# Layer 0 attention: products in groups of two units, and matmuls of 64 columns side by side

## The chip, the cores and the metric

One core of a Trainium2 chip runs the kernel. TensorE does matmuls, VectorE and ScalarE read their results out of PSUM, GpSimd works on SBUF alone, SyncE issues the DMAs. The metric is the device time of one execution in microseconds; the kernel before took 3059.29 us in the median of three runs (3054.16 to 3062.78).

## The reference, cut to what matters

The program has two layers, each an attention and a gated mixture of experts. The change is in the attention of layer 0 alone: 4 sequences of 1024 tokens, 16 query heads, 4 key/value heads of 64 columns. Keys are cut into 16 chunks of 64, and each chunk has a softmax of its own:

```python
scores = jnp.einsum('bhqd,bhckd->bhcqk', q, kc) * scale
w = jax.nn.softmax(scores.astype(jnp.float32), axis=-1).astype(q.dtype)
chunk_out = jnp.einsum('bhcqk,bhckd->bhcqd', w, vc)
sum_w = w.sum(axis=-1, keepdims=True)
combined = (chunk_out * sum_w).sum(axis=2)
total = sum_w.sum(axis=2)
out = combined / (total + 1e-09)
```

## The kernel before, in words

The attention is cut into 128 slots (`SLOTS`). A slot `h` is one head for one half of a sequence, 512 queries against 1024 keys; two slots that follow each other are two heads of the same half and make a pair. The order of all work is written out by hand: every engine runs one loop over `h` and works its instructions off strictly in that order, with semaphores between the engines. In turn `h` each engine has parts of several slots in hand.

What is done for a slot, in the order in which it passes through:

- `queries` (L1117 to L1126, once for a pair, in even turns): 128 columns of queries for two heads into PSUM bank 7. ScalarE copies them out (`whole_queries`, L503 to L510), makes the fp16 leading part in two copies on the two halves of the partitions (`q_leading`, L512 to L520), and GpSimd makes the rest (`q_rest`).
- `scores` (L1128 to L1139): a tile of 128 queries against 1024 keys into banks 0 and 1. Both matmuls take the leading parts only, 64 rows each, one on either half of the array's rows: the first 512 keys from `kst[0:D]`, the others from a copy `far_keys[D:P]`. Four tiles make a slot. There is one place for a tile's scores, so tile `t` waits until VectorE has taken the maxima of the tile before it (`s_max`).
- `maxima` (VectorE, L787 to L793): for each query and chunk the negative maximum, over the 1024 columns.
- `turn_maxima` (L1141 to L1149): a transpose of the maxima into bank 7. It waits until bank 7 is free (`bank_free`: the queries copied, a shared key or value used up). ScalarE's `max_rows` copies them behind the queries' rest.
- `turned_scores` (L1151 to L1163): eight units of 128 keys against 512 queries, two matmuls with 128 rows and columns each, into banks 2 and 3 in turn. Unit `u` waits until the exponent of unit `u - 2` is out (`e_ready`). ScalarE's `exps` follow.
- GpSimd adds the eight units up (`sum_units`); `sum_chunks` (L1165 to L1176) adds over the 64 rows of a chunk, four fp32 matmuls of 32 columns side by side; VectorE's `invert` takes the reciprocal; `spread_inverse` (L1178 to L1185) spreads it over the rows; VectorE's `normalize` multiplies, two units at a time, in place.
- `products` (L1187 to L1198): for a pair and a unit, two fp32 matmuls of 64 columns side by side, one for each head, into bank 4. `quarter` (L1200 to L1204) puts one unit in each of four places of a turn. ScalarE's `output` (L559 to L564) reads the sum, and `project_output` (L1206 to L1216, in odd turns) projects it.
- `project_shared` (L1101 to L1114, in some odd turns): keys or values of a later group. For a key ScalarE copies the leading part to `kst` and `kst2` and, for the far half, to `far_keys` (`copy_shared`, L541 to L557); VectorE subtracts it to leave the low part in `kst[D:P]` (`keys_rest`, L777 to L785).

ScalarE's order in a turn: exponent 0, `max_rows` of slot h + 1, exponent 1, `q_leading` of h + 3, exponents 2 to 5, `output` (even turns), exponent 6, `whole_queries` (even turns), `copy_shared`, exponent 7. VectorE's: maxima 0 of slot h + 2, normalize, maxima 1, invert, normalize, maxima 2, (a step of the convolution in some turns), normalize, maxima 3, `keys_rest`, normalize. TensorE's is in the loop at L1223 and is quoted below.

## Time and profile before

| | us |
|---|---|
| median of three runs | 3059.29 |
| the profiled execution, its own time | 3056.32 |
| its span, first to last instruction | 3054.5 |

| engine | busy us | share of the span |
|---|---|---|
| TensorE (matmuls) | 2800.0 | 92% |
| VectorE | 2228.9 | 73% |
| ScalarE | 1801.6 | 59% |
| GpSimd | 1339.6 | 44% |

A matmul's busy time in the profile runs from its start to a modelled end, which lies beyond the start of the next matmul when they follow without a gap; so starts are compared with starts. PE is TensorE's matmuls and PEld its loads of weights, DVE is VectorE, ACT is ScalarE, POOL is GpSimd. A row of a timeline has the start and the length in us, the engine, the line, the operation, what it writes and reads, its shape and how many instructions the row holds; in brackets the idle time before it and what ended it.

### The profile page before, as it was taken

To read this page: it belongs to the slowest core of one execution; us is meant where nothing else is said; L and a number is where in the kernel's file an instruction comes from. 1 tells how busy PE (TensorE), PEld (TensorE's weight loads), DVE (VectorE), ACT (ScalarE), POOL (GpSimd) and SP (SyncE) were. 2 spreads that over 40 slices of the span, in tenths; PEclk is the share of its full clock that TensorE was granted. 3 is DMA by queue.
4 is the path that set the end of the run, shared out by engine and by line. 5 is a ranking of instruction groups with operands and counts; after the bars stand their busy time and mean duration, and the time that the engine had idled before them with its cause. 6 is when DMAs were issued, how large, how long until landed. Compare 5 with 4: busy or idle time off the path is not lost.

```text
span 3054.5 us, 52922 instructions
## 1 busy us (share of the span) xinstructions
PE 2800.0 (92%) x17488; PEld 1433.7 (47%) x17488; DVE 2228.9 (73%) x3234; ACT 1801.6 (59%) x3510; POOL 1339.6 (44%) x1186
## 2 busy tenths in 40 slices
PE   5879999999999999999999976999979989899898
PEld 3523333333333333333333334777747746667567
DVE  5068887888878888878888865888857557466475
ACT  4356566666566665666666634888855445445454
POOL 1067787777877777877778850000010000000000
PEclk9889999999999999999999985999989999999899
DMA  3000000000000000000000001000000000000000
GB/s 87 1 1 1 1 1 1 1 1 1 1 1 1 1 1 1 1 1 1 1 1 1 1 8 55 1 0 0 0 1 1 1 7 0 7 0 0 7 0 7
DMA packets 25276, 15.42 MB, mean 5 GB/s; under 512 B 7821, under 2 KB 23201, under 8 KB 25121
## 3 DMA queue, kind: packets, MB, share of 16 engines
q1 hardware_dynamic: 25120, 13.43, 1.7%
q8 instruction: 88, 1.44, 0.2%
q14 instruction: 68, 0.55, 0.1%
HBM read 11.33 MB, written 2.10 MB: 4 GB/s over the span
## 4 chain that ended last, share of the span: by engine, by line
PE 77%; DVE 15%; issue 5%; ACT 2%; POOL 0%; DVEq 0%; POOLq 0%; ACTq 0%
PE ps L1196 13%; PE ps L1161 8%; PE ps L1426 7%; PE ps L1162 6%; PE ps L1138 4%; PE ps L1184 4%; DVE big L806 4%; PE ps L1358 3%; DVE negm L792 3%; DVE negm L957 2%; PE ps L1367 2%; PE ps L1213 2%; PE ps L1320 2%; PE ps L1322 2%; PE ps L1321 2%
## 5 line engine op out<-in xcount | busy, mean ns | idle before, releaser
L409 POOL TENSOR_TENSOR att_t<-att_t,big 128x512 f32<-128x512 f32 x768 | 983.7, 1281 | 132.2 <-ACT big L539 62.5
L539 ACT ACTIVATE big<-ps 128x512 f32<-128x512 f32 x1024 | 596.6, 596 | 529.8 <-PE ps L1162 523.1
L792 DVE TENSOR_REDUCE negm<-ps 128x16 f32<-128x1024 f32 x512 | 623.2, 1217 | 141.5 <-PE ps L1139 135.1
L806 DVE TENSOR_TENSOR big<-big,ps 128x1024 f32<-128x1024 f32 x512 | 613.7, 1200 | 27.8 <-PE ps L1184 27.0
L1196 PE MATMUL ps<-big 128*64 128x512 f32 x2048 | 556.3, 623 | 0.7 <-ACT big L564 0.7
L1161 PE MATMUL ps<-qhi,kst 128*128 128x512 f16 x1024 | 398.5, 389 | 0.1
L1162 PE MATMUL ps<-q,kst 128*128 128x512 f16 x1024 | 390.6, 381 | 0.0
L654 ACT ACTIVATE big<-ps 128x512 f32<-128x512 f32 (+3 forms) x384 | 168.1, 489 | 250.9 <-PE ps L1397 188.6
L1426 PEld LDWEIGHTS ps<-vbd,big 128*128 128x128 f32 x2304 | 285.3, 193 | 41.6 <-issue 29.0
L436 POOL COPY wq_dup<-wt 128x64 f32 (+1 forms) x32 | 7.6, 236 | 676.8 <-PE ps L1358 676.7
L1426 PE MATMUL ps<-vbd,big 128*128 (+1 forms) x2304 | 295.9, 275 | 0.0
L1161 PEld LDWEIGHTS ps<-qhi,kst 128*128 128x128 f16 x1024 | 98.8, 96 | 359.4 <-issue 219.6
L409 POOL TENSOR_TENSOR att_t<-big 128x512 f32<-128x512 f32 x128 | 165.2, 1291 | 218.9 <-ACT big L539 218.1
L1138 PE MATMUL ps<-kst,qhi 64*128 64x512 f16 x512 | 200.9, 392 | 57.8 <-DVE negm L792 56.0
L957 DVE TENSOR_REDUCE negm<-ps 128x1 f32<-128x128 f32 (+7 forms) x256 | 191.8, 749 | 45.5 <-PE ps L1370 42.9
L1138 PEld LDWEIGHTS ps<-kst,qhi 64*128 64x128 f16 x512 | 47.4, 93 | 362.2 <-issue 265.2
L1139 PE MATMUL ps<-big,qhi 64*128 64x512 f16 x512 | 201.3, 393 | 0.0
L397 POOL TENSOR_TENSOR q<-big,qhi 64x512 f16<-64x512 f32 x128 | 147.2, 1150 | 111.1 <-ACT qhi L520 111.1
L427 POOL MEMSET kst<- 64x2048 f16 x1 | 2.3, 2283 | 423.1 <-DVE big L917 423.1
L1196 PEld LDWEIGHTS ps<-big 128*64 128x64 f32 x2048 | 102.6, 135 | 172.3 <-issue 169.1
L800 DVE RECIPROCAL zinv<-ps 128x128 f32<-128x128 f32 x128 | 122.2, 955 | 79.8 <-PE ps L1174 75.2
L1320 PE MATMUL ps<-vbd,big 128*128 128x128 f16 x1024 | 178.1, 219 | 1.2 <-DVE big L901 1.1
(211 smaller groups left out, 5077.6 us busy)
## 6 DMA issues: line engine op xcount, KB each, us to landing
x_sb<-in_L_attn_hidden_states SPq DMA_DIRECT2D x4, 512.0 KB, 6.2
big<-in_L_ffn_W SPq DMA_DIRECT2D x8, 256.0 KB
big<-in_L_ffn_w SPq DMA_DIRECT2D x1, 2048.0 KB, 8.3
out_x<-x_sb SPq DMA_DIRECT2D x4, 512.0 KB, 3.2
big<-in_L_attn_Wqkv SPq DMA_DIRECT2D x1, 768.0 KB, 7.6
big<-in_L_attn_w_q SPq DMA_DIRECT2D x1, 512.0 KB, 7.3
big<-in_L_attn_w_o SPq DMA_DIRECT2D x1, 512.0 KB, 5.4
vcur<-in_positions SPq DMA_DIRECT2D x2, 256.0 KB, 3.9
```

Of the source, the lines that this page charges most:

```text
L409: last = nc.gpsimd.tensor_tensor(w, e[:, 0] if u == 1 else w, e[:, u], ALU.add)
L539: nc.scalar.activation(weights_of(h)[:, u, :], ps[:, 2 + u % 2, :], ACT.Exp).then_inc(e_ready, 1)
L792: nc.vector.tensor_reduce(negm[h % 2][:, t, 0:16], s_ps.rearrange("p (u c r) -> p c u r", u=U, c=NCH), mybir.AxisListType.XY, ALU.max, neg ...
L806: nc.vector.tensor_tensor(e, e, ps[:, 5, :].unsqueeze(1).to_broadcast([P, 2, BANK]), ALU.mult).then_inc(p_ready, 1)
L957: nc.vector.tensor_reduce(negm1[:, t % HALF, :], s_ps[:, 0:(t + 1) * P], AX, ALU.max, negate=True).then_inc(s1_max, 1)
L1138: nc.tensor.matmul(ps[:, 0, :], qhi[i][0:D, tile], kst[0:D, g, 0:BANK], start=True, stop=True)
L1139: nc.tensor.matmul(ps[:, 1, :], qhi[i][D:P, tile], far_keys[D:P, g, :], start=True, stop=True).then_inc(s_psum, 1)
L1161: nc.tensor.matmul(dst, kst[:, g, u * P:(u + 1) * P], qhi[i][:, cols], start=True, stop=False)
L1162: nc.tensor.matmul(dst, kst2[:, g, u * P:(u + 1) * P], q2[i][:, cols], start=False, stop=True).then_inc(st_psum, 1)
L1196: last = nc.tensor.matmul(ps[m * D:(m + 1) * D, 4, :], V[:, g, u, :], weights_of(2 * k + m)[:, u, :], start=(u == 0), stop=(u == U - 1))
L1320: nc.tensor.matmul(dst, hi, w_hi, start=(f == 0), stop=False)
L1426: last = nc.tensor.matmul(ps[:, 4 + t % 2, 0:D + 1], big1[:, half, blk, bass.ds(t % HALF * P, P)], v1[:, bass.ds(h, 1), blk, :].rearrange( ...
```

## The change

Products go in two places of a turn instead of four, two units in each: in odd turns `h` units 0 to 3 of the pair of slots h - 3 and h - 2, in even turns units 4 to 7 of the pair h - 4 and h - 3. Scores are no longer two matmuls of 64 rows with leading parts only; each bank is written by two matmuls with 128 rows and 64 columns, so that leading and low parts of the keys meet the doubled queries, and `far_keys` with its copy goes. Turned scores, queries and chunk sums are each split into matmuls of 64 columns; for the chunk sums two matmuls that share an output are added up, with a table that has zeros on both sides (96 columns). In TensorE's order scores 1 now stand before the products, the output projection behind turned scores 3, and scores 0 of slot h + 3 before the queries and the shared projection. On VectorE the normalize of units 6 and 7 comes before the inverse.

```diff
--- before.py
+++ after.py
@@ -77,7 +77,7 @@
         ident_f16 = sb("ident_f16", [P, P], F16)
         negm = [sb(f"negm_{i}", [P, HALF, 32]) for i in range(2)]
         mhl = sb("mhl", [P, HALF, 32], F16)
-        chunk_rows = sb("chunk_rows", [P, 32])
+        chunk_rows = sb("chunk_rows", [P, 96])
         row_chunks = sb("row_chunks", [P, 4, P])
         zinv = sb("zinv", [P, P])
         att_t = [sb(f"att_t{i}", [P, 8, P]) for i in range(2)]
@@ -216,7 +216,6 @@
         fourth_region = flat2[:, 0:T * BANK].rearrange("p (u q) -> p u q", q=BANK)
         V = flat2[:, T * BANK:T * BANK + NKV * T * D].rearrange("p (g u d) -> p g u d", g=NKV, d=D)
         outs = flat2[:, 12 * BANK:14 * BANK].rearrange("p (a q) -> p a q", a=2)
-        far_keys = flat2[:, 14 * BANK:16 * BANK].bitcast(F16).rearrange("p (g k) -> p g k", g=NKV)
         q_whole = flat2[:, 14 * BANK:16 * BANK].rearrange("p (a q) -> p a q", a=2)
 
         hmids = [w.rearrange("p (f t) -> p f t", f=F0 // P) for w in (spare, flat2[:, 0:F0 // P * S])]
@@ -547,8 +546,6 @@
                     if b:
                         act.wait_ge(st_psum, ((b - 1) * 2 * NH + NH + 4 * g + 4) * U)
                     nc.scalar.copy(kst[:, g, cols], ps[:, 7, :])
-                    if i:
-                        nc.scalar.copy(far_keys[D:P, g, :], ps[D:P, 7, :])
                     nc.scalar.copy(kst2[0:D, g, cols], ps[0:D, 7, :]).then_inc(k_hi, 1)
                 else:
                     act.wait_ge(v_psum, b * NKV + g + 1)
@@ -699,9 +696,10 @@
             do(nc.vector.tensor_copy(ident_h[:], ident[:]))
             do(nc.vector.tensor_reduce(row_chunk[:], ident[:].rearrange("p (s c) -> p c s", c=16), AX, ALU.add))
             nc.vector.tensor_copy(ident_f16[:], ident[:])
+            do(nc.vector.memset(chunk_rows[:], 0.0))
             for i in range(2):
-                nc.vector.tensor_reduce(chunk_rows[:, i * 16:(i + 1) * 16], ident[:].rearrange("p (c r) -> p c r", c=16), AX,
-                                        ALU.add)
+                nc.vector.tensor_reduce(chunk_rows[:, 32 + i * 16:48 + i * 16], ident[:].rearrange("p (c r) -> p c r", c=16),
+                                        AX, ALU.add)
             for j in range(4):
                 last = nc.vector.tensor_copy(row_chunks[:, j, :].rearrange("p (c r) -> p c r", c=16),
                                              wide(ident[:, 32 * j:32 * j + 16], P // 16))
@@ -826,10 +824,10 @@
                     normalize(h - 2, 2)
                 if more:
                     maxima(h + 2, 1)
+                if later:
+                    normalize(h - 2, 3)
                 if late:
                     invert(h - 1)
-                if later:
-                    normalize(h - 2, 3)
                 if more:
                     maxima(h + 2, 2)
                 if h % 2 and pair_left(h) is not None and pair_left(h) % (NH // 2) == NH // 2 - 1:
@@ -1121,9 +1119,10 @@
                 bank_free(h)
                 bank_turned(h)
                 pe.wait_ge(conv_ready, b + 1)
-                nc.tensor.matmul(ps[:, 7, :], wt[:, col["q"] + head * D:col["q"] + (head + 2) * D],
-                                 hcurs[b % 2][:, half * BANK:(half + 1) * BANK], start=True,
-                                 stop=True).then_inc(q_psum, 1)
+                for m in range(2):
+                    last = nc.tensor.matmul(ps[m * D:(m + 1) * D, 7, :], wt[:, col["q"] + (head + m) * D:col["q"] + (head + m + 1) * D],
+                                            hcurs[b % 2][:, half * BANK:(half + 1) * BANK], start=True, stop=True)
+                last.then_inc(q_psum, 1)
 
             def scores(h, t):
 
@@ -1134,9 +1133,12 @@
                     pe.wait_ge(k_ready, (b * NKV + g + 1) * W1B)
                 if h or t:
                     pe.wait_ge(s_max, h * HALF + t)
-                tile = slice(cols.start + t * P, cols.start + (t + 1) * P)
-                nc.tensor.matmul(ps[:, 0, :], qhi[i][0:D, tile], kst[0:D, g, 0:BANK], start=True, stop=True)
-                nc.tensor.matmul(ps[:, 1, :], qhi[i][D:P, tile], far_keys[D:P, g, :], start=True, stop=True).then_inc(s_psum, 1)
+                for c in range(W1B):
+                    for m in range(2):
+                        tile = slice(cols.start + t * P + m * D, cols.start + t * P + (m + 1) * D)
+                        last = nc.tensor.matmul(ps[m * D:(m + 1) * D, c, :], qhi[i][:, tile],
+                                                kst[:, g, c * BANK:(c + 1) * BANK], start=True, stop=True)
+                last.then_inc(s_psum, 1)
 
             def turn_maxima(h):
 
@@ -1157,10 +1159,12 @@
                     pe.wait_ge(q_ready, h + 1)
                 if h * U + u >= 2:
                     pe.wait_ge(e_ready, h * U + u - 1)
-                dst = ps[:, 2 + u % 2, :]
-                nc.tensor.matmul(dst, kst[:, g, u * P:(u + 1) * P], qhi[i][:, cols], start=True, stop=False)
-                nc.tensor.matmul(dst, kst2[:, g, u * P:(u + 1) * P], q2[i][:, cols], start=False,
-                                 stop=True).then_inc(st_psum, 1)
+                for lhs, rhs in ((kst, qhi[i]), (kst2, q2[i])):
+                    for m in range(2):
+                        keys = slice(u * P + m * D, u * P + (m + 1) * D)
+                        last = nc.tensor.matmul(ps[m * D:(m + 1) * D, 2 + u % 2, :], lhs[:, g, keys], rhs[:, cols],
+                                                start=(lhs is kst), stop=(lhs is kst2))
+                last.then_inc(st_psum, 1)
 
             def sum_chunks(h):
 
@@ -1170,9 +1174,11 @@
                 bank_free(h + 1)
                 if h + 2 < SLOTS:
                     pe.wait_ge(mt_ready, h + 3)
-                for j in range(4):
-                    last = nc.tensor.matmul(ps[32 * j:32 * j + 32, 7, P:2 * P], chunk_rows[:], sums[h % 2][:, j * P:(j + 1) * P],
-                                            start=True, stop=True)
+                for i in range(2):
+                    for m in range(2):
+                        j = 2 * m + i
+                        last = nc.tensor.matmul(ps[m * D:(m + 1) * D, 7, P:2 * P], chunk_rows[:, 32 - 32 * i:96 - 32 * i],
+                                                sums[h % 2][:, j * P:(j + 1) * P], start=(i == 0), stop=(i == 1))
                 last.then_inc(z_psum, 1)
 
             def spread_inverse(h):
@@ -1184,24 +1190,22 @@
                     last = nc.tensor.matmul(ps[:, 5, j * P:(j + 1) * P], row_chunks[:, j, :], zinv[:], start=True, stop=True)
                 last.then_inc(zb_psum, 1)
 
-            def products(k, u):
-
+            def products(h, i):
+
+                k, first = (h - 3) // 2 if h % 2 else (h - 4) // 2, (0 if h % 2 else 4) + 2 * i
+                if not 0 <= k < SLOTS // 2:
+                    return
                 b, head, g, half = head_of(2 * k)
-                if u == 0:
-                    pe.wait_ge(v_ready, b * NKV + g + 1)
-                    if k:
-                        pe.wait_ge(o_ready, k)
-                pe.wait_ge(p_ready, (2 * k + 1) * 4 + u // 2 + 1)
-                for m in range(2):
-                    last = nc.tensor.matmul(ps[m * D:(m + 1) * D, 4, :], V[:, g, u, :], weights_of(2 * k + m)[:, u, :],
-                                            start=(u == 0), stop=(u == U - 1))
-                last.then_inc(pv_psum, 1)
-
-            def quarter(h, q):
-
-                k, u = (h // 2 - 2, 5 + q) if h % 2 == 0 and q < 3 else (h // 2 - 1, 0 if h % 2 == 0 else 1 + q)
-                if 0 <= k < SLOTS // 2:
-                    products(k, u)
+                for u in range(first, first + 2):
+                    if u == 0:
+                        pe.wait_ge(v_ready, b * NKV + g + 1)
+                        if k:
+                            pe.wait_ge(o_ready, k)
+                    pe.wait_ge(p_ready, (2 * k + 1) * 4 + u // 2 + 1)
+                    for m in range(2):
+                        last = nc.tensor.matmul(ps[m * D:(m + 1) * D, 4, :], V[:, g, u, :], weights_of(2 * k + m)[:, u, :],
+                                                start=(u == 0), stop=(u == U - 1))
+                    last.then_inc(pv_psum, 1)
 
             def project_output(k):
 
@@ -1226,41 +1230,39 @@
                     turned_scores(h, 0)
                 if 0 <= h + 1 < SLOTS:
                     turn_maxima(h + 1)
-                quarter(h, 0)
                 if more:
                     scores(h + 2, 1)
+                products(h, 0)
                 if here:
                     turned_scores(h, 1)
-                if h % 2 and pair_left(h) is not None:
-                    project_output(pair_left(h))
-                if here:
                     turned_scores(h, 2)
                 if late:
                     sum_chunks(h - 1)
-                quarter(h, 1)
                 if more:
                     scores(h + 2, 2)
                 if here:
                     turned_scores(h, 3)
+                if h % 2 and pair_left(h) is not None:
+                    project_output(pair_left(h))
+                if here:
                     turned_scores(h, 4)
                 if late:
                     spread_inverse(h - 1)
+                if here:
+                    turned_scores(h, 5)
                 if more:
                     scores(h + 2, 3)
-                if here:
-                    turned_scores(h, 5)
-                quarter(h, 2)
+                products(h, 1)
                 if here:
                     turned_scores(h, 6)
+                if 0 <= h + 3 < SLOTS:
+                    scores(h + 3, 0)
                 if pair_asked(h) is not None:
                     queries(h)
                 if shared_of(h) is not None:
                     project_shared(h)
-                if 0 <= h + 3 < SLOTS:
-                    scores(h + 3, 0)
                 if here:
                     turned_scores(h, 7)
-                quarter(h, 3)
 
 
             norm_pe(1)
```

## Rows read from the trace of the kernel before

**Rows 1.** The page: engines, and shares of the chain of waits.

```profile
PE 2800.0 (92%) x17488; PEld 1433.7 (47%) x17488; DVE 2228.9 (73%) x3234; ACT 1801.6 (59%) x3510; POOL 1339.6 (44%) x1186
...
PE 77%; DVE 15%; issue 5%; ACT 2%; POOL 0%; DVEq 0%; POOLq 0%; ACTq 0%
```

**Rows 2.** Busy time by stretch: PE, PEld, DVE, ACT, POOL (instructions), granted clock, DMA, GB/s.

```profile
359.88:363.29 3.41, 3.41 (x9) 0.56 (x8) 3.14 (x3) 0.60 (x1) 2.56 (x3) 0.50 0.02 5
771.00:774.00 3.00, 0.85 (x5) 0.18 (x4) 3.00 (x4) 1.44 (x3) 2.71 (x3) 1.00 0.00 0
300.00:1000.00 700.00, 668.62 (x3492) 243.31 (x3487) 578.98 (x515) 439.26 (x881) 548.51 (x437) 1.00 0.00 1
```

**Rows 3.** Timeline of TensorE over an even and an odd slot.

```profile
1732.89 0.27 PE L1149 MATMUL ps<-ident,negm 128*128 128x128 f32 x1
...
1741.45 1.02 PE L1124 MATMUL ps<-hcur_odd,wt 128*128 128x512 f32 x2
...
1744.71 0.27 PE L1149 MATMUL ps<-ident,negm 128*128 128x128 f32 x1
1744.91 1.08 PE L1196 MATMUL ps<-big 128*64 128x512 f32 x4
1745.93 0.39 PE L1138 MATMUL ps<-kst,qhi 64*128 64x512 f16 x1
...
1746.25 0.39 PE L1161 MATMUL ps<-qhi,kst 128*128 128x512 f16 x1
...
1746.69 1.05 PE L1213 MATMUL ps<-wt,big 128*128 128x128 f32 x8
1747.58 0.38 PE L1161 MATMUL ps<-qhi,kst 128*128 128x512 f16 x1
...
1748.11 0.43 PE L1174 MATMUL ps<-att_t,chunk_rows 128*32 128x128 f32 x8
1748.46 1.08 PE L1196 MATMUL ps<-big 128*64 128x512 f32 x4
...
1756.77 0.27 PE L1149 MATMUL ps<-ident,negm 128*128 128x128 f32 x1
```

**Rows 4.** Timeline of one product unit: weights, then the second round's.

```profile
1752.70 0.20 PEld L1196 LDWEIGHTS ps<-big 128*64 128x64 f32 x4 [0.42 <-issue]
...
1752.76 0.14 PEld L1196 LDWEIGHTS ps<-big 128*64 128x64 f32 x2
...
1753.18 0.60 PE L1196 MATMUL ps<-big 128*64 128x512 f32 x2
```

**Rows 5.** Timeline of ScalarE and TensorE: query copy, turned scores 1, exponent 2.

```profile
1743.11 0.59 ACT L510 ACTIVATE big<-ps 64x512 f32<-64x512 f32 x1
...
1758.53 0.38 PE L1162 MATMUL ps<-q,kst 128*128 128x512 f16 x1
...
1760.69 0.60 ACT L539 ACTIVATE big<-ps 128x512 f32<-128x512 f32 x1
```

**Rows 6.** Timeline around one key projection, all engines.

```profile
1015.57 1.02 PE L1108 MATMUL ps<-vcur,wk_dup 128*128 128x512 f32 x2
...
1017.22 0.58 ACT L551 CAST big<-ps 64x512 f16<-64x512 f32 x1
...
1018.42 0.69 DVE L784 TENSOR_TENSOR kst<-ps,kst 64x512 f16<-64x512 f32 x1 [2.71 <-ACT kst L552]
...
1019.27 0.30 PE L1149 MATMUL ps<-ident,negm 128*128 128x128 f32 x1 [0.27 <-DVE kst L784]
...
1020.29 1.22 DVE L792 TENSOR_REDUCE negm<-ps 128x16 f32<-128x1024 f32 x1
...
1021.56 0.39 PE L1138 MATMUL ps<-kst,qhi 64*128 64x512 f16 x1 [0.99 <-DVE negm L792]
```

**Rows 7.** Line L784 from 200 to 1775 us: lengths in ns (least, median, most).

```profile
L784 DVE TENSOR_TENSOR kst<-ps,kst x26: 694/695/696, 243.3 to 1511.3; 64x512 f16<-64x512 f32 x26
```

**Rows 8.** Timeline of VectorE: a convolution step.

```profile
1180.30 3.22 DVE L773 SCALAR_TENSOR_TENSOR hcur_odd<-xnt,conv_wg,hcur_odd 128x1024 f32<-128x1024 f32 x1
```

## The prediction

> **What bounds the kernel now.** I read the page's engine shares and its chain of waits first: TensorE is busy for 92% of the span and holds 77% of the chain, VectorE 15% [rows 1]. The change touches only the layer-0 attention, so I then read the table by stretches: from 300 to 1000 us TensorE is busy 668.6 of 700 us at full clock, VectorE 579, GpSimd 549, ScalarE 439 [rows 2]. Next came the timeline of TensorE over two slots without keys or values, one with queries (even) and one with an output projection (odd). They take 1744.71 - 1732.89 = 11.82 and 1756.77 - 1744.71 = 12.06 us [rows 3], and one instruction follows the other with hardly a gap. So in these slots the order of TensorE's own queue is the bound, and what counts is the sum of what stands in that queue, plus any wait that the new order opens.
>
> Part of that sum is no arithmetic. A pair of score matmuls (512 columns each, on two halves of the rows) starts at 1745.93 and the turned scores behind it at 1746.25, so 0.32 us, while two turned matmuls behind each other take 0.44 (1746.25 to 1746.69), 0.215 each [rows 3]. The missing 0.10 is the array running empty before it is divided differently. A unit of products (fp32, two rounds) takes 1.02 from start to the next start [rows 3]: second weights 0.06 behind the first, second round 0.42 behind those weights [rows 4], so 0.06 + 2 x 0.427 + 0.10. The weights of the second round are thus hidden, those of the first one after a change of division are not: 0.06 for 64 columns, about 0.11 for 128 columns of fp32 (an estimate, twice 0.06), 0.01 for 128 columns of fp16.
>
> **What the new order costs without waits.** Everything in a slot now uses 64-column divisions except the transpose of the maxima, the spread of the inverses, the output projection and the shared projections. Fifteen changes of division in each slot become four (even) or six (odd). Leaving and re-entering costs 0.10 + 0.11 and 0.10 + 0.06, together about 0.35 us per excursion (0.20 and 0.15). Against this, scores no longer split the rows: with 128 rows a tile needs two rounds of 0.215 instead of one, four tiles, +0.86 us a slot. The chunk sums took about 0.21 of arithmetic in their 0.35 [rows 3] and now need four rounds of 0.107. Per slot:
> turned scores 8 x 0.43 = 3.45; scores 4 x 0.43 = 1.72; products 4 units x 0.855 = 3.42; chunk sums 0.43; transpose 0.11 + 0.35; spread 0.89 (as the eight equal matmuls of the projection, 1746.69 to 1747.58 [rows 3]) + 0.35. That is 10.72. An even slot adds queries 0.855 = 11.58; an odd one the projection 0.89 + 0.35 = 11.96. Together 23.54 against 23.88 now: the ledger alone gives back only 0.34 us in two slots. The swap on VectorE (normalize before invert) belongs here: the spread now waits for the inverse alone, and I count no stall at it.
>
> I take the 64-column fp16 rounds at 0.215. No row shows one, but the fp32 products run two such halves at once with the weights hidden [rows 4]; if the halves ran one after the other, each of the 24 rounds would add 0.215.
>
> **The waits that open.** Products were filler: one unit stood in four places of a slot. Now two units stand in two places, and three results are asked for sooner than ScalarE or VectorE can give them.
>
> (a) Turned scores 4 need exponent 2, which on ScalarE stands behind exponent 1 and both copies of the leading queries. From the second matmul of turned scores 1 (1758.53) to the end of that exponent (1760.69 + 0.60) takes 2.76 [rows 5], then 0.03 and weights 0.06: 2.85. In an even slot TensorE now has between them 0.215 + turned scores 2 (0.43), sums 0.43, scores 0.43, turned scores 3 (0.43) = 1.94. Wait 0.91; the product unit and the divisions that hid it are gone. In an odd slot the projection (1.24) stands there and hides it. Behind the wait stand spread, scores 3 and the second products, and so VectorE's next normalize.
>
> (b) The transpose at the head of an odd slot uses the bank of the queries and waits until ScalarE has copied them. Query matmul 1741.45 [rows 3] to the end of the second copy, 1743.11 + 0.59 = 1743.70 [rows 5], is 2.25, and 0.05 to the reaction. TensorE arrives after queries 0.855, turned 7 and turned 0 (0.86) and the drain 0.10, at 1.81. Wait 0.49. Until now scores 0 and a unit of products (1.02) came between.
>
> (c) Scores 1 of an even slot need maximum 0: scores 0 started, 0.215 to the second round, 0.39 for it [rows 6], 0.04, maximum 1.22 [rows 6], 0.05 = 1.92. TensorE arrives after scores 0, turned 7, turned 0 (1.29) and the transpose with its drains and weights (0.42) = 1.71. Wait 0.21. In odd slots the queries before it cover this.
>
> Two slots: 23.54 + 0.91 + 0.49 + 0.21 = 25.15, against 23.88, +1.27. Of the 64 pairs two are incomplete at the ends: 62 x 1.27 = +79 us.
>
> (d) Keys. 26 key projections lie between 200 and 1775 us [rows 7], all at the end of odd slots. VectorE stands at the key's low half until ScalarE has copied the key: 2.71 us idle in the one shown, then low half, a normalize and maximum 0 [rows 6]. From the key's matmul (1015.57) to the end of the low half (1018.42 + 0.69) is 3.54, to the end of maximum 0 (1020.29 + 1.22) is 5.94. This key had three copies; the one at 1017.22 goes (0.59 with its spacing). So new: low half ready at 2.95, the transpose at about 3.1, maximum 0 at 5.35, scores 1 at 5.46. TensorE is now there much sooner: key 0.855, 0.15, turned 7 and 0 (0.86), 0.21 = 2.08 for the transpose, 2.35 for scores 1, since scores 0 moved ahead of the key and the products behind scores 1. Waits of 1.0 and 2.1, together 3.11, less 0.21 already counted: 2.90; and 0.35 for the excursion. Today the two waits are 0.27 and 0.99 behind the modelled ends [rows 6], about 1.4 with the tail of a matmul, 0.6 less for keys with two copies: mean 1.1. Each key costs 2.90 + 0.35 - 1.1 = 2.15 more: 26 x 2.15 = +56. The fifteen value projections hold no such chain, 0.35 each: +5.
>
> (e) The convolution steps on VectorE (3.22 for the one shown [rows 8]) get up to 1.2 us of VectorE's new idle time in front of the spread: 9 steps, 0 to -11, taken at -5. The memset of the larger table lies in the preparation, beside the loads: nothing. GpSimd, 549 of 700 us busy [rows 2], has the same work and longer slots for it: nothing.
>
> (f) The clock. In 359.88 to 363.29 the granted clock was 0.50, the 1.2 GHz level, behind a TensorE idle of over 2 us; in 771 to 774 TensorE was busy 0.85 us in 3 and kept 1.00 [rows 2]. The two waits of a key, 1.0 and 2.1 us with one transpose between, are of this kind. If the clock falls for 3.4 us, 1.7 are lost: 26 x 1.7 = 44 if always, none if never. I take half, +22.
>
> Sum: 3056.3 + 79 + 56 + 5 - 5 + 22 = 3213 us for this execution; the profiled one lies 3 us under the median of the three runs, so 3215 for a median.
>
> Here a rule of the skill speaks against the change. The Trainium skill, TensorEngine Tiling (Array Packing), Restrictions and Gotchas, says that dividing by columns excludes the fast weight load. The traces agree that there is a price, 0.06 against 0.01 us, and show it hidden in the second round of products. If it stayed open in all rounds the sum would be that of the second rival.
>
> **The rivals.** First, the other side: the ledger decides, and the waits find cover. Place: the queue of TensorE in each slot; price: -0.34 a pair, -21; keys and values 41 x 0.35 = +14, convolutions -5: 3044. It decides if (a), (b) and (c) together stay under 0.34 us in two slots. For it speaks that no such wait stands in rows 3; against it that each is a fixed chain on an engine working in order. 6%.
> Second, weights of 64 columns open in every fp16 round: 24 x 0.06 = 1.4 a slot, of which the waits cover about a third: 128 x 1.0 = +128, 3340. Rows 4 speak against it. 7%.
> Third, the key waits stay as they are (VectorE catches up) and the clock holds: 3056 + 79 + 14 - 5 = 3144. For it: VectorE is idle a fifth of the time. Against: it stands at the low half in order. 15%.
> Fourth, the clock falls at every key, for one or two such stretches: 3191 + 44 to 3191 + 88, about 3257. 12%.
> Fifth, the halves don't run side by side: 24 x 0.215 x 128 = +660, over 3700. 2%.
> My forecast: 58%.
>
> **Numbers.** Likeliest 3215; its own range 3165 to 3250. The range of 8 in 10 takes in the third and fourth: 3110 to 3285. About 0.3% (9 us) is what a measurement tells from no change. The first rival splits into faster 5% and same 3%; some mixture of small waits at the edge of the third adds 1% to each; slower 90%.
>
> **What would show it.** Even slots of about 12.5 and odd ones of 12.65 without keys, between transposes; in even slots a gap of 0.9 before turned scores 4, released by ScalarE; 0.5 before the transpose of odd slots, released by the query copy; in key slots 1.0 and 2.1, released by VectorE; no drain between scores, products and turned scores. Pairs of slots at 23.5 would make me wrong by the waits; score tiles under 0.43 or fp16 rounds over 0.22, by the ledger.

## The result, and the profile after

The changed kernel takes 3204.7 us, median of four runs (3199.6 to 3206.1), against 3058.5 (3054.2 to 3062.8) for the kernel before: 1.0475 times as long, interval 1.0456 to 1.0494. The forecast was 3215, range 3110 to 3285. The profiled execution took 3199.57 us against 3056.32, so the traces have 143.3 us to explain.

The page of the changed kernel, its busy rows (columns as [rows 1]) and its chain by engine:

```profile
PE 2835.1 (89%) x20688; PEld 1634.9 (51%) x20688; DVE 2225.4 (70%) x3235; ACT 1775.7 (56%) x3494; POOL 1344.8 (42%) x1186
...
PE 76%; DVE 11%; ACT 7%; issue 6%; POOL 0%; DVEq 0%; ACTq 0%; POOLq 0%
```

Against [rows 1] TensorE's share of the span falls from 92% to 89%, and in the chain ScalarE now stands with 7% instead of 2%, while VectorE falls from 15% to 11%. A chain in which a second engine gains while the first one's busy share falls is what new waits look like.

Where the time lies is told by the first and the last transpose of the attention, here the group of that line in each trace (count, least, median and largest ns, first and last start); first the kernel before:

```profile
L1149 PE MATMUL ps<-ident,negm x128: 272/273/447, 161.0 to 1779.3; 128*128 128x128 f32 x128
```

then the changed kernel:

```profile
L1151 PE MATMUL ps<-ident,negm x128: 299/300/448, 164.3 to 1929.9; 128*128 128x128 f32 x128
```

The 127 slots between them took 1618.3 us before and 1765.6 now, 147.3 more. All of the loss is there.

TensorE's waits of the changed kernel from 200 to 1900 us (what waited, for whom; us in total, times, longest):

```profile
PE ps L1139 <- DVE negm L790: 55.0, 28, 2.0
PE ps L1165 <- ACT big L538: 41.1, 61, 0.7
PE ps L1151 <- ACT big L509: 37.3, 61, 0.8
PE ps L1151 <- DVE kst L782: 26.6, 27, 1.0
PE ps L1180 <- POOL att_t L408: 0.6, 3, 0.2
```

Four waits carry nearly all of it. Two come once in each pair of slots (61 times): turned scores for an exponent (wait a) and the transpose for the query copy (wait b). Two come once at each key: the transpose for the low half of the key, 1.0, and scores 1 for maximum 0, 2.0 (step d).

One pair of slots without keys, on TensorE's timeline (start, length, engine, line, operation, count, and in brackets the idle time before it and its releaser). It answers to [rows 3]:

```profile
1843.84 0.30 PE L1151 MATMUL ps<-ident,negm 128*128 128x128 f32 x1 [0.53 <-ACT big L509]
1844.07 0.62 PE L1139 MATMUL ps<-kst,qhi 128*64 128x512 f16 x4
...
1855.22 0.41 PE L1165 MATMUL ps<-qhi,kst 128*64 128x512 f16 x2
...
1855.77 0.33 PE L1151 MATMUL ps<-ident,negm 128*128 128x128 f32 x1
1856.19 0.62 PE L1139 MATMUL ps<-kst,qhi 128*64 128x512 f16 x4
...
1858.36 0.38 PE L1165 MATMUL ps<-qhi,kst 128*64 128x512 f16 x2
1858.58 0.38 PE L1165 MATMUL ps<-q,kst 128*64 128x512 f16 x2
...
1860.09 0.38 PE L1165 MATMUL ps<-qhi,kst 128*64 128x512 f16 x2
...
1861.40 0.41 PE L1165 MATMUL ps<-qhi,kst 128*64 128x512 f16 x2 [0.71 <-ACT big L538]
...
1867.80 0.38 PE L1165 MATMUL ps<-qhi,kst 128*64 128x512 f16 x2
...
1868.93 0.30 PE L1151 MATMUL ps<-ident,negm 128*128 128x128 f32 x1 [0.53 <-ACT big L509]
```

Read the starts, not the idle times: the ends of matmuls are modelled. Turned scores that follow each other without a wait are 0.43 apart. Turned 4 starts 1861.40 - 1860.09 = 1.31 behind turned 3, so 0.88 late (a). The transpose stands 0.55 behind the turned scores before it where nothing is late (1855.22 to 1855.77), and 1.13 in the other case (1867.80 to 1868.93): 0.58 late (b). Scores 1 start 0.23 behind the transpose in the first slot and 0.42 in the second: 0.19 late (c). The pair is 11.93 + 13.16 = 25.09 us, of which 1.65 are waits and 23.44 the sum of the instructions.

### The profile page after: what moved, and what is told of

It reads as the page before. It is cut to its first block, busy times and chain, and to the rows that moved or that the text cites. A ratio compares the mean times of both kernels' runs of the same rounds, so it can differ in the third digit from the quotient of the medians.

```text
span 3197.8 us, 59307 instructions
## 1 busy us (share of the span) xinstructions
PE 2835.1 (89%) x20688; PEld 1634.9 (51%) x20688; DVE 2225.4 (70%) x3235; ACT 1775.7 (56%) x3494; POOL 1344.8 (42%) x1186
## 4 chain that ended last, share of the span: by engine, by line
PE 76%; DVE 11%; ACT 7%; issue 6%; POOL 0%; DVEq 0%; ACTq 0%; POOLq 0%
PE ps L1206 14%; PE ps L1165 10%; PE ps L1139 7%; PE ps L1428 6%; PE ps L1190 4%; PE ps L1360 3%; DVE negm L790 2%; DVE negm L955 2%; PE ps L1369 2%; PE ps L1217 2%; PE ps L1123 2%; PE ps L1322 2%; PE ps L1324 2%; PE ps L1323 2%; PE ps L1394 2%
## 5 line engine op out<-in xcount | busy, mean ns | idle before, releaser
L538 ACT ACTIVATE big<-ps 128x512 f32<-128x512 f32 x1024 | 584.2, 596 | 570.0 <-PE ps L1165 565.4
L1206 PE MATMUL ps<-big 128*64 128x512 f32 x2048 | 510.5, 622 | 0.7 <-ACT big L561 0.7
L1165 PE MATMUL ps<-qhi,kst 128*64 128x512 f16 x2048 | 402.9, 390 | 42.9 <-ACT big L538 42.8
L1165 PE MATMUL ps<-q,kst 128*64 128x512 f16 x2048 | 395.1, 382 | 0.0
L1139 PE MATMUL ps<-kst,qhi 128*64 128x512 f16 x2048 | 323.5, 397 | 70.6 <-DVE negm L790 66.0
L1206 PEld LDWEIGHTS ps<-big 128*64 128x64 f32 x2048 | 151.6, 145 | 214.7 <-issue 137.5
L1165 PEld LDWEIGHTS ps<-qhi,kst 128*64 128x64 f16 x2048 | 116.9, 110 | 266.6 <-ACT big L538 111.3
L396 POOL TENSOR_TENSOR q<-big,qhi 64x512 f16<-64x512 f32 x128 | 157.9, 1233 | 113.6 <-ACT qhi L519 113.6
L1165 PEld LDWEIGHTS ps<-q,kst 128*64 128x64 f16 x2048 | 117.4, 111 | 140.7 <-issue 101.9
L1139 PEld LDWEIGHTS ps<-kst,qhi 128*64 128x64 f16 x2048 | 104.9, 111 | 149.8 <-DVE negm L790 75.3
```

The lines of the kernel that those rows point to most:

```text
L396: nc.gpsimd.tensor_tensor(q2[i][0:D, cols], q_whole[0:D, h % 2], qhi[i][0:D, cols], ALU.subtract).then_inc(q_ready, 1)
L538: nc.scalar.activation(weights_of(h)[:, u, :], ps[:, 2 + u % 2, :], ACT.Exp).then_inc(e_ready, 1)
L1139: last = nc.tensor.matmul(ps[m * D:(m + 1) * D, c, :], qhi[i][:, tile], kst[:, g, c * BANK:(c + 1) * BANK], start=True, stop=True)
L1165: last = nc.tensor.matmul(ps[m * D:(m + 1) * D, 2 + u % 2, :], lhs[:, g, keys], rhs[:, cols], start=(lhs is kst), stop=(lhs is kst2))
L1206: last = nc.tensor.matmul(ps[m * D:(m + 1) * D, 4, :], V[:, g, u, :], weights_of(2 * k + m)[:, u, :], start=(u == 0), stop=(u == U - 1))
```

## The experiments

Each kernel was timed in three rounds on the same chip as the kernel before. Ratios are to the kernel before (medians 3053.6 to 3054.9 there) with their 95% interval. Differences from the changed kernel are differences of medians from different rounds, in which the kernel before was 4 to 5 us apart. A "pair" is two slots without keys or values, as above.

The theory: the new order takes the filler out of three short chains, and the matmuls themselves cost about what they did. The rival: the new shapes are what costs. The first three kernels divide the change. VectorE's changed order (normalize before the inverse) counts as part of the new order; no kernel has it alone.

**Products back in their four places** (the new shapes and the rest of the new order stay):

```diff
-                products(h, 0)
...
-                products(h, 1)
+                quarter(h, 0)
...
+                quarter(h, 3)
```

> The changed kernel with one thing undone: products go back to one unit in each of four places of a turn (behind the transpose of the maxima, behind the chunk sums, behind scores 3, behind turned scores 7); 64-column matmuls, scores before queries and the rest stay. Theory of the waits (the loss is what the new places uncover): a pair of plain slots falls from 25.09 to about 23.6 us, which is the sum of TensorE's queue, so 62 x 1.5 = -92; at each of 26 keys the wait falls from 3.1 to about 1.4, -39; the clock falls at few keys, -36: 3030 to 3060 us, no slower than before. Rival, that the 64-column form itself costs (doubled score rounds, drains that stay): the pair stays over 24.5 and the time over 3150.

Measured: 3118.4 us, 1.0205 [1.0188, 1.0222]: between the two expectations. Pairs took 12.34 + 12.03 = 24.37. The waits (a) and (b) are gone, but a new one has come, TensorE's largest from 200 to 1900 us:

```profile
PE ps L1139 <- DVE negm L790: 86.7, 150, 3.2
```

Scores 0 now wait about 0.43 for maximum 3 in every slot, since the change put them ahead of the queries and only a unit of products and turned 6 stand before them. 24.37 - 2 x 0.43 = 23.51: the ledger of the prediction, 23.54, holds, and I had overlooked a chain that the two-unit groups happen to cover.

**The new order alone** (all matmuls in their old shapes, order and grouping of the change):

```diff
-                for c in range(W1B):
-                    for m in range(2):
...
+                nc.tensor.matmul(ps[:, 0, :], qhi[i][0:D, tile], kst[0:D, g, 0:BANK], start=True, stop=True)
+                nc.tensor.matmul(ps[:, 1, :], qhi[i][D:P, tile], far_keys[D:P, g, :], start=True, stop=True).then_inc(s_psum, 1)
```

> The other half alone: the new order and the products in two places, VectorE's swap too, but scores, turned scores, queries and chunk sums in their old shapes (scores on two halves of the rows, with far_keys). Theory of the waits: the queue's sum is lower still, about 22.3 us a pair (no doubled scores, fewer divisions for products), but the three waits stay, 0.96 + 0.58 + 0.3, so about 24.1 a pair against 23.9 before; keys wait about 3 us as in the changed kernel and the clock falls there: 3120 to 3160 us. Rival, that the 64-column form is the loss: under 3080.

Measured: 3175.9 us, 1.040 [1.0383, 1.0418], 121 us: 16 us above the expected range and far from the rival. The order alone gives over four fifths of the loss. Its trace shows which parts. Between its transposes a pair takes 11.34 + 13.09 = 24.43 us, 0.55 more than before, and the 26 pairs with keys take 145 us more than as many plain ones, just as in the changed kernel (56 in the kernel before). So the loss at the keys, with that of the clock, needs the order only. Of the 1.21 us that a pair lost, the other 0.66 come with the new shapes, which in the old order (next) add 0.21.

**The new shapes alone** (64 columns side by side, but the order, the four places and VectorE's order of before):

```diff
-                if 0 <= h + 3 < SLOTS:
-                    scores(h + 3, 0)
...
+                quarter(h, 2)
...
+                if 0 <= h + 3 < SLOTS:
+                    scores(h + 3, 0)
```

> The kernel before with the new shapes alone (scores, turned scores, queries and chunk sums in 64 columns, far_keys gone); order, the four places of the products and VectorE's order as before. Theory of the waits: the queue's sum in the new shapes is 23.54 us a pair (x1 shows 24.37 with two waits of 0.43 before scores 0, so 23.51 without), and the old order leaves no long wait: a pair of 23.5 to 23.7 against 23.9 before, a key 0.25 dearer for its change of division: 3035 to 3065 us, no change that matters. Rival, that the new shapes themselves cost what x1 lost (3118): 3090 or more.

Measured: 3058.3 us, 1.0015 [1.0006, 1.0025]: no difference that counts. In the old order the shapes don't cost; they don't give their 0.34 a pair either. Pairs took 12.45 + 11.64 = 24.09, 0.55 over the ledger. Most of it stands at one place of its TensorE timeline:

```profile
1753.50 0.38 PE L1165 MATMUL ps<-q,kst 128*64 128x512 f16 x2
1754.15 0.62 PE L1139 MATMUL ps<-kst,qhi 128*64 128x512 f16 x4 [0.27 <-DVE negm L790]
```

Two such rounds are 0.22 apart, here 0.65 lie between the starts: the scores wait 0.43 for a maximum. Taking drains out of the queue brings TensorE sooner to results that come when they came before.

The next three work on single waits of the changed kernel.

**The leading queries one exponent later** (ScalarE's copies of the leading queries behind exponent 2):

```diff
+                if here:
+                    exps(h, range(2, 3))
...
-                    exps(h, range(2, 6))
+                    exps(h, range(3, 6))
```

> The changed kernel with ScalarE's two copies of the leading queries moved from in front of exponent 2 to behind it. Theory: the wait of turned scores 4 in even slots (0.91 us in the sum) goes, 62 x 0.91 = -56, so about 3148; even slots 12.25 instead of 13.16 between transposes. Rival: another wait stands right behind it (GpSimd's rest of the queries, the exponents 3 to 5, which now come after the copies) and takes it up: less than 20 us gained, over 3185.

Measured: 3164.6 us, 1.0363 [1.0346, 1.0381], 40 us below the changed kernel where 56 were expected. A pair fell from 25.09 to 24.18, by just the 0.91 that (a) was priced at; the rest was given back where VectorE adds the gated output of the attention to x (`add_gated`). That is done in seven slots of this stretch; the four without values went from 11.93 to 13.21. The addition itself became longer, here its group (least, median and largest ns) in the changed kernel and in this one:

```profile
L814 DVE TENSOR_TENSOR x_sb<-x_sb,vbd x7: 704/706/716, 438.7 to 1800.3; 128x512 f32<-128x512 f32 x7
```

```profile
L816 DVE TENSOR_TENSOR x_sb<-x_sb,vbd x7: 2796/2799/2804, 430.0 to 1761.1; 128x512 f32<-128x512 f32 x7
```

**First products ahead of the transpose** (in front of the transpose and scores 1 instead of behind them):

```diff
+                products(h, 0)
...
-                products(h, 0)
```

> The changed kernel with the first two product units moved ahead of the transpose of the maxima and of scores 1; no division is added. Theory: the waits for the query copy (0.49) and for maximum 0 (0.21) are covered, -43 with 62 pairs, exponent 1 comes 0.1 later behind the turned maxima, +6; at the keys the wait before the transpose (1.0) goes and that before scores 1 falls to about 1.4 in all, -39; the clock falls at few keys, -36: about 3090. Rival: the later transpose delays the copies of the maxima so that turned scores 0 or the chunk sums wait instead: over 3145. If the clock goes on falling at the keys: about 3125.

Measured: 3132.0 us, 1.0244 [1.0226, 1.0262], 73 below the changed kernel, where about 115 were expected. (b) and (c) are gone and a key costs 2.5 us instead of 4.1; the clock fell 4 times in the attention against 24, and at no key: three of the four stand beside convolution steps. A pair fell only from 25.09 to 24.72. Given back: 0.18 a slot around the chunk sums and scores 2, and the slots with convolution steps and gated additions, which had become free and cost again (below).

**Both.**

> x4 and x3 together: the changed kernel with the first products ahead of the transpose, and the copies of the leading queries behind exponent 2. Theory: the waits are separate and add: a pair 24.72 - 0.81 = 23.9, from 3132 to 3075 to 3100 us. Rival: they share a cause and the gain is under 20 us.

Measured: 3122.2 us, 1.0221 [1.0198, 1.0243], only 10 below the one before; the rival was right. Pairs fell from 24.72 to 24.46 and not to 23.9. The row of wait (a) with the products first, 200 to 1860 us:

```profile
PE ps L1165 <- ACT big L538: 28.0, 62, 0.6
```

and its successor, 200 to 1900 us, when the exponent comes earlier too (the code stands two lines lower in this kernel, so turned scores are L1167):

```profile
PE ps L1192 <- DVE zinv L800: 32.7, 63, 1.1
...
PE ps L1167 <- ACT big L538: 0.8, 2, 0.4
```

The wait was taken away and stands 0.5 us further down the queue, at the spread, which now waits for the inverse. An item that nobody is late for any more shows the next one behind it.

**The shared projection early** (keys and values projected behind scores 3, their copies ahead of exponent 6; all else as changed). It tests step (d) and the clock together:

```diff
+                if shared_of(h) is not None:
+                    copy_shared(h)
...
-                if shared_of(h) is not None:
-                    copy_shared(h)
...
+                if shared_of(h) is not None:
+                    project_shared(h)
...
-                if shared_of(h) is not None:
-                    project_shared(h)
```

> The changed kernel with the shared projection (keys, values) moved from behind scores 0 to behind scores 3, ahead of the second products, and its copies on ScalarE from behind to ahead of exponent 6. Theory of the keys: the key is now copied while TensorE works on 1.7 us of products, the wait before the transpose (1.0) goes, that before scores 1 falls from 2.1 to about 0.6, and with no long idle the clock stays up: a key costs about 1.6 instead of 4.1 us more than a plain pair, plus 1.65 at each of the 23 falls of the clock that the changed kernel shows: 26 x 2.5 + 38 = 103, so about 3100 us. If the falls of the clock do not come from the idle at the keys: about 3140. Rival: the chain over ScalarE and VectorE is only moved, not hidden: over 3170.

Measured: 3097.8 us, 1.0141 [1.0124, 1.0158], 107 below the changed kernel. Its waits from 200 to 1900 us, and its stretch from 300 to 1000 us (columns as [rows 2]):

```profile
PE ps L1165 <- ACT big L538: 43.9, 65, 0.7
PE ps L1151 <- ACT big L509: 37.3, 61, 0.7
...
PE ps L1139 <- DVE negm L790: 9.0, 27, 1.1
```

```profile
300.00:1000.00 700.00, 659.61 (x4749) 319.01 (x4745) 563.21 (x503) 421.42 (x855) 539.15 (x428) 1.00 0.00 1
```

Waits (a) and (b) stand as they were, the row of the key's low half is gone, and the maximum's fell from 55.0 to 9.0. A key costs 1.5 us over a plain pair instead of 4.1, and behind 200 us the clock fell nowhere in the attention. So the falls hang on these waits. Not all of the 107 us undoes the loss: a key cost 2.15 in the kernel before, and 26 x (2.15 - 1.5), some 17 us, are gained beyond it. That leaves about 90 of 146, three fifths of the loss, for the two waits of a key and the clock behind them.

The last four look for a version that beats both.

**Four places, moved** (one unit ahead of the transpose, behind the sums, behind scores 3 and behind turned 6):

```diff
+                quarter(h, 0)
...
+                quarter(h, 3)
```

> x1 with two of its four product places moved: the first from behind the transpose to ahead of it, the last from behind turned scores 7 to ahead of scores 0, so that a unit stands wherever a result is late (query copy, exponent 2, maximum 3, maximum 0). Theory: the pair falls from 24.37 to the sum of the queue, 23.55, which is the floor of this form; keys wait about 2.3 us instead of 1.4, since one unit less lies between the key and scores 1: 3070 to 3110 us. Rival: the pair stays over 24, then the queue's sum in 64 columns is larger than I worked out.

Measured: 3140.3 us, 1.0282 [1.026, 1.030]: a miss. The wait at scores 0 was covered, but the chunk sums came to wait. They use bank 7 beside the turned maxima and so need ScalarE's copies of those (`max_rows`), and the transpose now comes a unit of products later. GpSimd's last addition, ScalarE's copies and the sums' load of weights in one slot:

```profile
1834.12 1.27 POOL L408 TENSOR_TENSOR att_t<-att_t,big 128x512 f32<-128x512 f32 x1 [0.72 <-ACT big L538]
1834.55 1.10 ACT L529 ACTIVATE q<-ps 32x128 f16<-32x128 f32 x4
1835.77 0.45 PEld L1180 LDWEIGHTS ps<-att_t,chunk_rows 128*64 128x64 f32 x8 [0.67 <-POOL att_t L408]
```

The bracket names GpSimd, but that addition had ended at 1835.39; the copies end at 1835.65, 0.12 ahead of the load. In this pair the sums start 0.82 behind the turned scores before them (1834.98 to 1835.80) where 0.43 is free of waits, and a unit of products 0.91 (1828.90 to 1829.82), also where 0.43 is free. That unit opens the next pair in bank 4 and starts 0.10 behind the end of ScalarE's `output`, 1829.72. Pairs took 24.51, and the clock fell 11 times in the attention.

**Everything in 64 columns** (transpose, spread, output and shared projections too, so that the array is never divided anew; moved places and early shared projection):

```diff
-                    last = nc.tensor.matmul(ps[:, 5, j * P:(j + 1) * P], row_chunks[:, j, :], zinv[:], start=True, stop=True)
+                    for m in range(2):
+                        last = nc.tensor.matmul(ps[m * D:(m + 1) * D, 5, j * P:(j + 1) * P], row_chunks[:, j, m * D:(m + 1) * D], zinv[:],
+                                                start=True, stop=True)
```

> x6 with the rest of the slot in 64 columns too (transpose of the maxima as a product with the identity, spread, output projection, keys, values), so that no change of division is left, and with the shared projection moved up behind scores 3 and its copies on ScalarE ahead of exponent 6. Theory: the queue's sum is 3.45 + 1.72 + 3.42 + 0.43 + 0.21 + 0.86 + 0.86 = 10.95 a slot; GpSimd's adds (about 11.2 a slot) become the bound: a pair of 22.3 to 22.5, keys about 0.9 each instead of 2.15 before: 2915 to 2975 us, faster than both kernels. Rival: GpSimd or VectorE in order give waits that take half of it: about 2990 to 3020.

Measured: 2979.0 us, 0.9755 [0.9733, 0.9777], just over the expected range, with pairs of about 23.8 where 22.3 to 22.5 were expected. The sums wait here too, once in each pair for ScalarE's copies of the maxima and 20 times for GpSimd (200 to 1900 us):

```profile
PE ps L1186 <- ACT q L529: 24.1, 62, 0.4
PE ps L1186 <- POOL att_t L408: 15.0, 20, 1.8
```

**And the sums late** (chunk sums behind scores 2, spread behind turned 5):

```diff
-                if late:
-                    sum_chunks(h - 1)
...
+                if late:
+                    sum_chunks(h - 1)
```

> x7 (all in 64 columns) with the chunk sums moved from behind turned scores 2 to behind scores 2, and the spread from behind turned scores 4 to behind turned scores 5. In x7 a plain pair takes 23.8 us against a queue of 21.9, and the chunk sums wait for GpSimd's last add, 0.4 and 0.6 us in the two slots looked at and 85 us in all. Theory: GpSimd's adds are a chain from exponent 1 to the sums, and 1.3 us more room lets it run at its own pace: a pair of 22.3 to 23, 2900 to 2945 us. Rival: the later inverse makes the spread and VectorE's normalize late, and the wait only moves there: within 15 us of 2979.

Measured: 2958.0 us, 0.9673 [0.9655, 0.9691], the best of all, 96.8 us below the kernel before in its own rounds, but between the theory and its rival. Pairs took 11.17 + 11.98 = 23.15. The sums no longer wait, though the theory had the wrong releaser for most of it: in plain pairs of the kernel above they load their weights 0.11 behind ScalarE's copies, and 0.38 or more behind GpSimd's last addition. What is left in the longer slots was not settled.

**And the leading queries late.**

> x8 with the copies of the leading queries behind exponent 2 on ScalarE as well. Theory: GpSimd's second add waits 0.4 us for exponent 2 in each slot; with that gone the chain is 0.3 to 0.4 us shorter: up to 128 x 0.35 = 45 us under x8 if GpSimd is still the bound there, no difference if TensorE's queue is. Rival: GpSimd's rest of the queries then waits for the copies, and x10 is slower than x8.

Measured: 2960.6 us, 0.9688 [0.967, 0.9706], no difference from the one above, as expected if TensorE's queue is the bound there; wait (a) no longer decides.

## Why the prediction came out as it did, step by step

**The account.** Pairs: 62 x (25.09 - 23.88) = +75. Keys without the clock: a key costs 4.1 us over a plain pair now and cost 2.15, 26 x 1.97 = +51. The clock: +39. Values: +5. Convolution steps: -20. Gated additions: -6. That is 144 of the 147 in the attention; the rest lies in its first slots. The prediction had +79, +56, +22, +5, -5 and no term for the gated additions. The total, 10 us from the forecast, owes something to luck: the clock was 17 us too cheap and the convolutions and gated additions 21 too dear, and the two nearly cancel.

**The ledger**: 23.44 to 23.51 measured, 23.54 predicted. The fp16 rounds of 64 columns are 0.216 apart (1858.36 to 1858.58 for two). The excursion for the transpose was 0.1 cheaper. The second rival, in which weights of 64 columns stand open in every round (3340 us), is refuted by that same 0.216, and so is the fifth. The Trainium skill, TensorEngine Tiling (Array Packing), Restrictions and Gotchas, Gotcha 2, has the fast weight load and dividing by columns exclude each other; the trace doesn't contradict it, it shows that the loads of 64 columns lie beside the round before. The price that the prediction read for it, 0.06 against 0.01 us, compares an fp32 row with an fp16 one. In fp16, where loads of 64 columns stand open (behind the spread of the changed kernel), the second round's are 0.03 behind the first's:

```profile
1863.04 0.11 PEld L1165 LDWEIGHTS ps<-qhi,kst 128*64 128x64 f16 x2
1863.07 0.11 PEld L1165 LDWEIGHTS ps<-q,kst 128*64 128x64 f16 x2
```

The second rival's price was thus about twice too high, had its premise held.

**Waits (a), (b), (c)**: 0.91, 0.49 and 0.21 predicted; 0.88, 0.58 and 0.19 measured, with the releasers named: ScalarE's exponent and its query copy. ScalarE's timeline shows the chain of (a) as the prediction laid it out:

```profile
1859.00 0.60 ACT L538 ACTIVATE big<-ps 128x512 f32<-128x512 f32 x1 [1.40 <-PE ps L1165]
1859.50 0.61 ACT L518 CAST qhi<-big 64x512 f16<-64x512 f32 x1
1860.11 0.62 ACT L519 CAST qhi<-big 64x512 f16<-64x512 f32 x1
1860.76 1.08 ACT L538 ACTIVATE big<-ps 128x512 f32<-128x512 f32 x2
```

Exponent 1, the two copies, then exponent 2, which frees the bank for turned 4 at 1861.40. What the prediction said would show it, even slots of 12.5 and odd ones of 12.65, was wrong in its split. From transpose to transpose (a), (b) and (c) all fall into the even slot: (b) delays the transpose that ends it, and (c) is its own scores 1. By the prediction's own terms that is 11.58 + 0.91 + 0.49 + 0.21 = 13.19 and 11.96; 13.16 and 11.93 were measured. The sum of the pair, 25.15, missed by 0.06.

**Keys** (step d): waits of 1.0 and 2.1 predicted. TensorE's timeline at one key of the changed kernel:

```profile
1644.48 1.13 PE L1106 MATMUL ps<-vcur,wk_dup 128*128 128x512 f32 x2
...
1646.21 0.38 PE L1165 MATMUL ps<-q,kst 128*64 128x512 f16 x2
1647.58 0.30 PE L1151 MATMUL ps<-ident,negm 128*128 128x128 f32 x1 [0.99 <-DVE kst L782]
1649.87 1.06 PE L1139 MATMUL ps<-kst,qhi 128*64 128x512 f16 x4 [2.00 <-DVE negm L790]
```

and VectorE's beside it:

```profile
1646.73 0.69 DVE L782 TENSOR_TENSOR kst<-ps,kst 64x512 f16<-64x512 f32 x1 [3.36 <-ACT kst L549]
1647.46 1.22 DVE L804 TENSOR_TENSOR big<-big,ps 128x1024 f32<-128x1024 f32 x1
1648.60 1.22 DVE L790 TENSOR_REDUCE negm<-ps 128x16 f32<-128x1024 f32 x1
```

VectorE stands 3.36 at the low half, then gives TensorE the transpose, does a normalize, and only then the maximum that scores 1 wait for: the same order as in [rows 6], only that TensorE's queue no longer has scores 0 and products to put between. Right in place, sign and size.

**The clock** (step f) is the term that was mis-sized. In the key just shown and in one where it held:

```profile
1649.79:1653.20 3.41, 3.33 (x10) 1.10 (x12) 3.37 (x4) 0.00 (x0) 0.00 (x0) 0.50 0.00 0
1443.50:1447.00 3.50, 3.37 (x28) 1.63 (x30) 3.46 (x4) 0.56 (x2) 0.00 (x0) 1.00 0.00 0
```

Both stretches begin right behind the same two waits. In the first the granted clock is 0.50, the 1.2 GHz level, in the second 1.00. That happened at 23 of 26 keys, two of them for twice as long; the slot grew by 1.63 for one such stretch (1.7 predicted) and about 2.5 for two. The prediction took half of the keys, from two stretches of the kernel before of which one fell and the other held. It told them apart by their work, but both have the same idle time before the scores, as the first matmul behind it shows in each:

```profile
359.78 0.52 PE L1138 MATMUL ps<-kst,qhi 64*128 64x512 f16 x1 [2.15 <-DVE negm L792]
...
773.62 0.37 PE L1138 MATMUL ps<-kst,qhi 64*128 64x512 f16 x1 [2.15 <-DVE negm L792]
```

So one in two was what its rows gave, and none of them had two waits close together, as a key now has. What decides between the 23 and the 3 is not settled.

**Convolutions** (step e) missed: 0 to -11 predicted, -20 measured. The reason given was free time of VectorE ahead of the spread. But the steps themselves became shorter too, as these groups of VectorE's timeline show (kernel, then count and least, median and largest ns); the kernel before:

```profile
L773 DVE SCALAR_TENSOR_TENSOR hcur_odd<-xnt,conv_wg,hcur_odd x4: 2316/2774/3228, 354.1 to 1196.8; 128x1024 f32<-128x1024 f32 x4
```

the changed one:

```profile
L771 DVE SCALAR_TENSOR_TENSOR hcur_odd<-xnt,conv_wg,hcur_odd x4: 1946/1949/1958, 374.6 to 1295.5; 128x1024 f32<-128x1024 f32 x4
```

and the kernel with the products first:

```profile
L771 DVE SCALAR_TENSOR_TENSOR hcur_odd<-xnt,conv_wg,hcur_odd x4: 3480/3484/3490, 369.5 to 1254.0; 128x1024 f32<-128x1024 f32 x4
```

One instruction, 1.95 or 3.48 us. The cost of a batch's convolutions goes along: about 7 us over plain slots before, 0.3 changed, and back with the products first, where a slot with such a step rose to 16.7, one fall of the clock included. The clock has a part in the kernel before too: it fell three times beside these steps (at 359.9, 1185.9 and 1203.0), about 1.55 us each by the batches with none, one and two falls, and in the changed kernel not once there. So of the 20 us about 5 are the clock and 6 the steps themselves, which shortened by 0.38, 1.27 and 0.37 us in each of three batches. Some 9 are left for the free time, within the range predicted for it; that is an estimate by subtraction, as no run separates the three. The prediction took the 3.22 of [rows 8] as a fixed length and asked only whether it was hidden.

**GpSimd**, costed at nothing: right for its additions. **The gated additions** on VectorE have no term in the prediction. In the kernel before, the four slots without values that hold one were 1.45 longer than others, and they lost that surplus (-6); the addition went from 1.08 to 0.70 us. GpSimd's copies for the keys of the next sequence stand in three of these four slots, but the fourth has none and had the same surplus.

**The rivals.** Waits covered (3044): refuted by the rows of the waits. Key waits as they are (3144): refuted by the 55.0 and 26.6 us. The clock at every key (3257): nearest in its premise, 23 of 26, but most of these keys have one stretch, so it cost 39 us where 44 to 88 stood; the rest of its distance is the convolutions and the gated additions.

## What to carry to other kernels

When an in-order queue is full, list for each result that it waits for what stands between request and use; an instruction that is moved or grouped leaves three or four chains that it covered, and their shortfall is the price: here the order alone cost 4.0% and the shapes alone nothing, though in the new order the same shapes cost 0.66 us a pair. A shape that saves time in the queue brings nothing while a result is due at its old time; it paid (3% below the kernel before) only when the whole slot took the same division and the places of the products, the sums and the shared projection were moved with it. After each wait removed, work out the next one in the queue before counting the gain: taking wait (a) out behind the moved products, about 0.8 us in each of 62 pairs, gave 10 us of some 50.

## What the runs showed of the hardware that was not expected

- Two waits of 1.0 and 2.0 us with one transpose between them were followed by the 1.2 GHz level at 23 of 26 places, in two of them for twice 3.4 us; with the shared projection early, where these waits are gone, it was not seen between 200 us and the end of the attention. In the kernel before, one wait of 2.15 us was followed by it at 359.78 us and another of 2.15 was not, at 773.62.
- A convolution step of one shape on VectorE took from 1.27 to 3.49 us in these kernels, with GpSimd busy beside it. In the changed kernel GpSimd's rest of the queries (L396) stretched instead, as the two timelines show at such a step:

```profile
1282.32 1.95 DVE L771 SCALAR_TENSOR_TENSOR hcur_odd<-xnt,conv_wg,hcur_odd 128x1024 f32<-128x1024 f32 x1
...
1283.14 2.14 POOL L396 TENSOR_TENSOR q<-big,qhi 64x512 f16<-64x512 f32 x1
```

The same instruction of GpSimd took 1.14 beside the 3.22 step of the kernel before, which started behind it. The 78 such steps in the thirteen traces follow one pattern: the instruction that started first kept its time. The 32 steps that started 0.04 us or more ahead of the rest of the queries took 1.27 to 2.02 us, and the rest took 2.1; the 43 that started later than that took 2.3 to 3.5, and the rest took 1.15. Three had no rest of the queries beside them. So the loss lands on either of the two engines, by which comes first.
